# Eleven looked-up tables instead of eight, eight steps of 256 samples, and a gram on pairs of samples

## Chip, cores, metric

One core of one Trainium2 chip runs the kernel. The metric is the device time in microseconds (us) of one execution. Names of engines: PE (TensorE), ACT (ScalarE), DVE (VectorE), POOL (GpSimd), SP (SyncE).

## What is computed

A recommender's top network for 2,048 samples. Each sample has 26 ids; id f picks a row of 128 numbers from table f. Ten tables have 1,000 rows, eight 1,250, seven 12,500, and one 125,000.

```python
e = jnp.stack([tbl_0[ids[:, 0]], ..., tbl_25[ids[:, 25]]], axis=1)     # 2048 x 26 x 128
sd = jnp.einsum('bfd,bd->bf', e, r_dense_features)                     # 26 dots with the dense vector
ss = jnp.einsum('bfd,bgd->bfg', e, e)                                  # dots of all pairs, f < g kept
h = jnp.concatenate([r_dense_features, sd, ss[:, iu, ju], r_dense_features], axis=1)
h = jnp.maximum(h @ W_top1 + b_top1, 0.0)                              # 607 -> 512
h = jnp.maximum(h @ W_top2 + b_top2, 0.0)                              # 512 -> 256
y = h @ W_top3                                                         # 256 -> 1
```

With the dense vector as number 27 there are 27 vectors a sample and 351 dots.

## The kernel before

The samples are 16 tiles of 128. Four tiles make a quad (512 samples, variable `q`), two make a duo (256, variable `d`). Everything up to the dots runs once a quad, the network once a duo.

**Two ways to fetch rows.** For 18 tables POOL issues an indirect DMA for each tile and table (L228), 288 in all, into `rows`, a ring of six groups of two tables by two tiles; PE turns each gathered 128x128 tile (L463) into `vec_bank`, and ACT copies it into `vecT` (L323). `vecT` holds, for each of a quad's 512 samples, the 27 vectors side by side, with the 128 dimensions on the partitions. The other eight tables, of 1,000 rows each, are held on the chip in `parts`, split into a high and a low part (L245 and L249 on DVE, L303 on ACT) for fp32r matmuls. A matmul (L433) spreads a table's 512 ids over all partitions into `id_bank`; DVE compares them with row numbers and writes one-hot columns, 125x1024 at a time, called a pack (L260, four packs a table, 32 a quad); and PE multiplies each pack with the table (L447: two chunks of 125 rows by two parts, four matmuls of 512 columns) into `sum_bank`, which ACT copies into `vecT` (L317).

**Gram.** For each sample PE loads its 26 vectors as weights and streams 26 (L473): 512 fp32 matmuls a quad, each two records in the trace, at four column positions of 32, so that four samples run side by side. They come in halves of a tile, 128 records each. ACT copies each half out of `vec_bank` in one 128x416 copy (L332), DVE transposes in blocks of 32 (L271) and makes 26 copies (L277) that pick the 351 dots; PE turns those (L487), ACT copies them (L340).

**Network.** Three layers on 256 samples: L495 and L499 (layer 1), L509 (layer 2), L517 (layer 3) on PE, each an fp32 matmul of 256 columns with two records; L349 and L356 on ACT drain them.

**Order.** All orders are written out by hand and each engine follows its own. In stage A of a quad PE runs through packs 8 to 31, and after each pack does what the dictionaries name: transposes of gathered rows (`ROWS_AFTER`), and the network of the quad before (`LAYER1_AFTER` and so on). Then PE waits until all sums are drained, and in the gram stage it alternates a half gram with a lookup pack of the next quad (`AHEAD` = 8 of them). In the last quad the network of one duo is left from stage A and that of two more stands beside and behind the gram. DVE's and ACT's programs follow the same order; `vec_bank`, `sum_bank`, `work_bank` and `id_bank` are pairs of PSUM banks used in turn; one-hot packs have a ring of eight.

The first quad is special: tables are loaded (three raw buffers), split and looked up one after the other while the gathers already run.

Of the kernel before, what the change touches and what calls it, by code (L numbers as in the profile page):

```python
# [17 lines left out]

def build(nc, dense_t, ids, ids_t, tables, weights, y):
    fp32, fp32r, fp16, i32 = (mybir.dt.float32, mybir.dt.float32r, mybir.dt.float16, mybir.dt.int32)  # L20
    ALU, ACT = mybir.AluOpType, mybir.ActivationFunctionType

    TD, TQ = 2, 4
    DUOS, QUADS = TILES // TD, TILES // TQ
    DS, QS = TD * P, TQ * P
# [6 lines left out]
    assert all(tables[f].shape[0] == RP * c for f, c in zip(ONEHOT, CH)) and NG % 2 == 0  # L32
# [10 lines left out]
    GROUPS = NG // FG  # L43
    ROWS_RING = 6
# [3 lines left out]
    HALF = 16  # L48
    BL = 32
    PAD = BL - GC  # L50
# [6 lines left out]
    ROWS_IN_A = 15  # L57
    ROWS_AFTER, ROWS_AT_FIRST = {}, {}
    for j in range(ROWS_IN_A):
        ROWS_AFTER.setdefault(max(AHEAD, 31 - 23 * (ROWS_IN_A - 1 - j) // 12), []).append(j)  # L60
        ROWS_AT_FIRST.setdefault(max(j, 31 - 5 * (ROWS_IN_A - 1 - j) // 2), []).append(j)
    ROWS_AFTER_GRAM = {0: [15], 1: [16, 17]}
    TURN_AFTER = {3: [0], 5: [1], RING - 1: [2], RING + 1: [3]}
    PAIRS_AFTER_GRAM = {2: 0, 3: 1}
    LAYER1_AFTER = {8: (0, 0), 9: (0, 1), 11: (0, 2), 13: (0, 3), 20: (1, 0), 22: (1, 1), 24: (1, 2), 26: (1, 3)}
    LAYER2_AFTER = {14: (0, 0), 16: (0, 1), 28: (1, 0), 29: (1, 1)}
    LAYER3_AFTER = {17: 0, 31: 1}
    PAIRS_AFTER = {18: 2, 19: 3}

    LAST_HALF = 20  # L70

    VEC_USES = 2 * GROUPS + 2 * TQ

    def rows_at(q, j):
        return VEC_USES * q + {15: 17, 16: 20, 17: 21}.get(j, j)

    def gram_at(q, t, h):
        return VEC_USES * q + {0: 15, 1: 18, 2: 22, 3: 24}[t] + h

# [3 lines left out]
    def pairs_of(c, n):  # L83
        end = PAD + PAIRS - c * (c + 1) // 2
        return slice(end - 1, end - 1 - n if end > n else None, -1)
# [4 lines left out]
    with ctx:  # L90
# [15 lines left out]
        lines = sb("lines", [65, BATCH], fp16)  # L106
        idsT = lines[0:NH, :]
        y_half = [lines[32 * (h + 1):32 * (h + 1) + 1, :].bitcast(fp32) for h in range(2)]
        ids_i = vecT[0:NH, :, :].rearrange("n s v -> n (s v)")[:, 0:BATCH].bitcast(i32)
        pick = sb("pick", [NH, NH, P], fp16)  # L110
        row_f = sb("row_f", [RP, CH_MAX])
        row_i = sb("row_i", [RP, CH_MAX], i32)
        ident = sb("ident", [P, P])

        late_len = max(2 * (PAD + PAIRS) + KT * DS + 3 * BL * GC + (M1 + M2) * DS, (RAWS + HIGHS) * CH_MAX * DIM)
# [10 lines left out]
        pairs = late_view(2 * (PAD + PAIRS)).rearrange("p (t m) -> p t m", t=2)  # L126
# [27 lines left out]
        gathered = [sem(f"gathered{n}") for n in range(ROWS_RING)]  # L154
        ones_set, ident_set, pick_set = sem("ones_set"), sem("ident_set"), sem("pick_set")
        rows_numbered, row_f_set = sem("rows_numbered"), sem("row_f_set")
        ids_cast = sem("ids_cast")
# [14 lines left out]
        def _(sp):  # L172
# [12 lines left out]
            def load_x(q):  # L185
                if q >= 2:
                    sp.wait_ge(work_filled, NW * (2 * (q - 2) + 1) + W2)
                sp.dma_start(xT[:, q % 2, :], dense_t[:, q * QS:(q + 1) * QS]).then_inc(x_loaded[q % 2], 16)
# [4 lines left out]
            for n in range(RAWS, NH):  # L193
                load_raw(n)
            sp.dma_start(w_all[:], weights[:, HID1:]).then_inc(weights_loaded, 16)
# [3 lines left out]
            for q in range(1, QUADS):  # L199
                load_x(q)  # L200
            sp.wait_ge(work_drained, NW * DUOS)
            for h in range(2):
                sp.dma_start(y.rearrange("(p h t) o -> h p (t o)", p=P, h=2)[h:h + 1],
                             y_half[h].rearrange("o (p t) -> o p t", p=P)).then_inc(y_stored, 16)
            sp.wait_ge(y_stored, 32)

        @block.gpsimd
        def _(pool):
            nc.gpsimd.memset(ident[:], 0.0).then_inc(ones_set, 1)
            nc.gpsimd.memset(pick[:], 0.0).then_inc(ones_set, 1)  # L210
            nc.gpsimd.iota(row_i[:], pattern=[[1, CH_MAX]], base=0, channel_multiplier=CH_MAX
                           ).then_inc(rows_numbered, 1)
            pool.wait_ge(ones_set, 2)
            nc.gpsimd.affine_select(out=ident[:], in_=ident[:], compare_op=ALU.not_equal, fill=1.0, base=0,
                                    pattern=[[-1, P]], channel_multiplier=1).then_inc(ident_set, 1)
            nc.gpsimd.affine_select(out=pick[:], in_=pick[:], compare_op=ALU.not_equal, fill=1.0, base=0,
# [410 lines left out]
```

## Time and profile before

| | us |
|---|---|
| median of 3 runs (420.17 to 422.94) | 421.37 |
| the profiled execution | 419.49 |
| its span, first to last instruction | 417.7 |
| PE busy (5392 matmul records) | 344.3 |
| POOL busy | 278.9 |
| DVE busy | 227.9 |
| ACT busy | 182.4 |

An execution is its span and 1.8 us around it. A busy engine is one with an instruction running; for PE a matmul counts until its results have arrived, so neighbours overlap.

### The profile page before, as it was taken

The page shows a single profiled execution, that of the slowest core. Times are in us where ns is not written, and L with a number is a line of the kernel's source. Part 1 is how long each engine was busy: PE and PEld are TensorE (multiplying, and loading weights), DVE is VectorE, ACT ScalarE, POOL GpSimd, SP SyncE. Part 2 cuts the span into 40 slices and gives each one's busy share as a digit, 9 for nine tenths or more (in the row PEclk, how much of TensorE's full clock was granted, in tenths as well). Part 3 has the DMA queues.
Part 4 walks back from the last instruction along what each step waited for, and adds up shares of the span by engine and source line. Part 5 has one row for each costly group of instructions (what it writes and reads, how often), then busy time and mean ns, then how long its engine had stood idle before and what let it go on. Part 6 is the DMA issues. An engine that isn't in the chain of part 4 may idle for free.

```text
span 417.7 us, 12166 instructions
## 1 busy us (share of the span) xinstructions
PE 344.3 (82%) x5392; PEld 262.5 (63%) x5392; DVE 227.9 (55%) x579; ACT 182.4 (44%) x221; POOL 278.9 (67%) x297
## 2 busy tenths in 40 slices
PE   0667498796869999997869999996879996987995
PEld 0445375474657868865647878765658784875763
DVE  4995479327588446219686465138696460343300
ACT  2175255433145564453164555543264475443231
POOL 7777777777777777777777777777777777710000
PEclk9998578989689999999989999999989999899999
DMA  8753613222222212222212222222222122200000
GB/s 188 180 134 89 227 49 103 55 55 57 58 53 55 54 50 55 78 53 60 57 52 57 52 50 57 77 55 59 56 53 56 51 55 54 55 23 5 2 0 1
DMA packets 11740, 26.93 MB, mean 64 GB/s; under 512 B 5177, under 2 KB 5305, under 8 KB 11553
## 3 DMA queue, kind: packets, MB, share of 16 engines
q0 software_dynamic: 9216, 18.89, 17.8%
q1 hardware_dynamic: 2472, 7.27, 6.4%
q8 instruction: 42, 0.69, 0.7%
q14 instruction: 10, 0.07, 0.1%
HBM read 26.14 MB, written 0.01 MB: 63 GB/s over the span
## 4 chain that ended last, share of the span: by engine, by line
PE 57%; POOL 24%; issue 12%; ACT 4%; DMA 2%; ACTq 0%
POOL rows L228 24%; PE sum_bank L447 18%; PE vec_bank L473 12%; PE work_bank L499 9%; PE work_bank L509 6%; PE vec_bank L463 5%; PE work_bank L495 3%; ACT vecT L323 3%; PE work_bank L517 2%; PE id_bank L433 1%; DMA rows<-in_tbl,ids_all 1%; PE work_bank L487 1%; DMA ids_all<-in_ids 1%; ACT late L349 1%; ACT lines L356 0%
## 5 line engine op out<-in xcount | busy, mean ns | idle before, releaser
L228 POOL DMA_INDIRECT rows<-in_tbl,ids_all x288 | 276.1, 959 | 88.1 <-issue 86.0
L260 DVE TENSOR_TENSOR onehot<-id_bank,row_f 125x1024 fp32r<-125x1024 f32 x128 | 150.3, 1216 | 60.0 <-PE sum_bank L447 31.2
L447 PE MATMUL sum_bank<-onehot,parts 125*128 125x512 f32 x512 | 157.7, 442 | 11.7 <-ACT vecT L317 5.4
L447 PEld LDWEIGHTS sum_bank<-onehot,parts 125*128 125x128 f32 x512 | 97.6, 204 | 39.1 <-issue 15.7
L323 ACT COPY vecT<-vec_bank 128x512 f32<-128x512 f32 x72 | 84.3, 1202 | 68.9 <-PE vec_bank L463 68.1
L271 DVE STREAM_TRANSPOSE late<-late 128x832 f32<-128x832 f32 x16 | 28.7, 1792 | 96.7 <-ACT late L332 96.7
L473 PE MATMUL vec_bank<-vecT 128*26 128x26 f32 x4096 | 54.2, 195 | 20.6 <-issue 10.8
L463 PE MATMUL vec_bank<-ident,rows 128*128 128x128 f32 x288 | 48.5, 301 | 27.2 <-DMA rows<-in_tbl,ids_all 24.6
L473 PEld LDWEIGHTS vec_bank<-vecT 128*26 128x26 f32 x4096 | 45.5, 106 | 35.6 <-issue 21.8
L463 PEld LDWEIGHTS vec_bank<-ident,rows 128*128 128x128 f32 x288 | 39.0, 156 | 41.0 <-DMA rows<-in_tbl,ids_all 29.2
L349 ACT ACTIVATE late<-work_bank,w_all 128x256 f32<-128x256 f32 x48 | 22.8, 476 | 56.6 <-PE work_bank L499 37.3
L499 PE MATMUL work_bank<-late,w_all 117*128 117x256 f32 x192 | 47.1, 380 | 0.1
L332 ACT COPY late<-vec_bank 128x416 f32<-128x416 f32 x32 | 16.2, 507 | 64.8 <-PE vec_bank L473 64.8
L317 ACT COPY vecT<-sum_bank 128x512 f32<-128x512 f32 x32 | 38.6, 1227 | 6.1 <-PE sum_bank L447 6.1
L499 PEld LDWEIGHTS work_bank<-late,w_all 117*128 117x128 f32 x192 | 36.2, 190 | 6.1 <-ACT late L340 1.0
L277 DVE COPY late<-late 128x1 f32<-128x1 f32 (+25 forms) x416 | 34.0, 190 | 1.9 <-DVE late L271 0.5
L509 PE MATMUL work_bank<-late,w_all 128*128 128x256 f32 x128 | 30.1, 381 | 1.3 <-ACT late L349 1.3
L509 PEld LDWEIGHTS work_bank<-late,w_all 128*128 128x128 f32 x128 | 23.4, 189 | 5.1 <-ACT late L349 2.1
L495 PE MATMUL work_bank<-xT,w_all 128*128 128x256 f32 x64 | 19.7, 389 | 0.1
L433 PE MATMUL id_bank<-lines,pick 8*128 8x512 f16 x32 | 13.2, 419 | 5.9 <-DVE lines L281 5.9
L303 ACT CAST parts<-late 125x1024 fp32r<-125x1024 f32 x8 | 8.4, 1052 | 19.4 <-DVE late L245 19.3
L495 PEld LDWEIGHTS work_bank<-xT,w_all 128*128 128x128 f32 x64 | 10.7, 190 | 1.4 <-issue 0.2
(23 smaller groups left out, 68.4 us busy)
## 6 DMA issues: line engine op xcount, KB each, us to landing
rows<-in_tbl,ids_all POOLq DMA_INDIRECT x288
late<-in_tbl SPq DMA_DIRECT2D x8, 480.0 KB
w_all<-in_weights SPq DMA_DIRECT2D x1, 1540.0 KB, 7.9
xT<-in_dense_t SPq DMA_DIRECT2D x4, 256.0 KB, 3.1
late<-in_weights SPq DMA_DIRECT2D x1, 256.0 KB, 2.7
ids_all<-in_ids SPq DMA_DIRECT2D x1, 208.0 KB, 2.9
late<-in_tbl SPq DMA_DIRECT2D x8, 20.0 KB
vecT<-in_ids_t SPq DMA_DIRECT2D x1, 64.0 KB
```

The source lines that it names most:

```text
L228: nc.gpsimd.indirect_dma_start(rows[:, g % ROWS_RING, n, t, :], None, tables[f], bass.IndirectOffsetOnAxis(ids_all[:, TD * d + t, f:f + 1], 0)
L260: nc.vector.tensor_tensor(onehot[:, use % RING, :, :], bass.AP(got.tensor, got.offset, [got.ap[0], [0, PW], [1, QS]]), bass.AP(numbers.ten ...
L271: nc.vector.transpose(turned.rearrange("p c i -> p (c i)"), dots[:, tile % 2, :, :].rearrange("p i c -> p c i")).then_inc(tile_turned, 1)
L277: last = nc.vector.tensor_copy(pairs[:, tile % 2, pairs_of(c, c + 1)], turned[:, c, 0:c + 1])
L317: nc.scalar.copy(vecT[:, :, place(ONEHOT[n] + 1)], sum_bank[use % 2][:]).then_inc(sum_drained, 1)
L323: nc.scalar.copy(vecT[:, s0:s0 + DS, low:high_place + 1:high_place - low].rearrange("d s v -> d v s"), vec_bank[use % 2][:].rearrange("d ( ...
L447: last = nc.tensor.matmul(sum_bank[into % 2][:], parts[:, part, CH_AT[n] + c0 + c, :], onehot[:, use % RING, c, :], start=(p % PER == 0 an ...
L463: last = nc.tensor.transpose(vec_bank[into % 2][:, (n * TD + t) * P:(n * TD + t + 1) * P], rows[:, use % ROWS_RING, n, t, :], ident[:])
L473: last = nc.tensor.matmul(vec_bank[into % 2][BL * j:BL * j + GC, i * GC:(i + 1) * GC], vecT[:, s, 0:GC], vecT[:, s, 1:VECS], start=True, s ...
L495: nc.tensor.matmul(out, w1x[:, cols], xT[:, d // 2 % 2, d % 2 * DS:(d % 2 + 1) * DS], start=True, stop=False)
L499: last = nc.tensor.matmul(out, w1p[:, b, cols], pairsT[0:KP, b, :], start=False, stop=(b == KT - 1))
L509: last = nc.tensor.matmul(work_bank[use % 2][:, 0:DS], w2_sb[:, b, m * P:(m + 1) * P], h1[:, b, :], start=(b == 0), stop=(b == M1 - 1))
```

## The change

- **Tables.** Three more tables are looked up: 22 and 0 (1,000 rows) and 5 (1,250 rows, ten chunks of 125 instead of eight). Fifteen are gathered, 30 gathers for 256 samples.
- **Steps.** Everything runs in eight steps of 256 samples (`STEPS`, `DS`). A lookup matmul has 256 columns. A pack is half a table: four chunks (five for table 5), eight matmuls (ten), and there are 22 packs a step; the ring of packs is five, and `AHEAD` is 4.
- **Gather buffers.** `rows` has eight groups, a place for each group of a step. POOL waits, before it gathers a group, for PE's transposes of that group in the step before.
- **Ids.** They are fp32r on 128 partitions (`idsT`, 16 rows for each step), and `pick` is a copy of the identity, of which one column is read 128 times as weights.
- **Gram.** `vecT` has 32 places a sample, the last five zero. One matmul takes two samples: 64 weight columns (2 x 32), 52 streamed columns (2 x 26), at two column positions of 64. Of each product half is used: 128 matmuls a step in eight quarters, after every second quarter a pack of the next step. ACT takes a quarter out in four copies of 32 partitions x 208.
- **Dots.** Nine copies instead of 26 move the dots after the transpose, in blocks of three columns; the list grows from 351 to 378 places (3 x 126), the surplus with zero weights.
- **End.** The last step's network runs alone after its gram. There are four stores of `y` instead of two.

The order of samples is changed on the host, so that pairs lie side by side. The core of the diff:

```diff
-ONEHOT = [4, 6, 7, 9, 10, 15, 17, 19]
+ONEHOT = [4, 6, 7, 9, 10, 15, 17, 19, 22, 0, 5]
...
-KT = 3
-KP = PAIRS // KT
+KT, KP = 3, 126
...
+def pair_blocks():
+    blocks, at = [], 0
+    for c0, n in [(0, 2)] + [(c, 3) for c in range(2, VECS - 1, 3)]:
+        width = max(c0 + n, 3)
+        blocks.append((c0, n, width, at))
+        at += n * width
+    assert at == KT * KP
+    return blocks
...
-    PER = 4
+    assert all(tables[f].shape[0] == RP * c and c % 2 == 0 for f, c in zip(ONEHOT, CH))
+
+    PER = 2
     PACKS = PER * NH
     PW = CH_MAX // PER
-    assert all(c == CH_MAX for c in CH)
-    RING = 2 * PER
-    AHEAD = 8
+    RING = 5
+    AHEAD = 4
...
+    ROWS_AT_FIRST = {2: 0, 4: 1, 7: 2, 9: 3, 11: 4, 13: 5, 16: 6, 19: 7}
+    ROWS_AFTER = {4: 0, 5: 1, 6: 2, 7: 3, 9: 4, 11: 5, 13: 6, 15: 7}
+    TURN_AFTER = {RING - 1: 0, RING: 1}
+    PAIRS_AFTER = {5: 0, 8: 1}
+    LAYER1_AFTER = {9: 0, 10: 1, 12: 2, 13: 3}
+    LAYER2_AFTER = {15: 0, 16: 1}
+    LAYER3_AFTER = 18
...
-        rows = sb("rows", [P, ROWS_RING, FG, TD, DIM])
-        xT = sb("xT", [P, 2, QS])
-        vecT = sb("vecT", [P, QS, VECS])
+        rows = sb("rows", [P, GROUPS, FG, TD, DIM])
+        xT = sb("xT", [P, 2, DS])
+        vecT = sb("vecT", [P, DS, BL])
         parts = sb("parts", [RP, PARTS, sum(CH), DIM], fp32r)
-        onehot = sb("onehot", [RP, RING, PW, QS], fp32r)
...
+            for d in range(STEPS):
+                for j in range(GROUPS):
+                    if d:
+                        pool.wait_ge(vec_filled, rows_at(d - 1, j) + 1)
+                    for n, f in enumerate(group(j)):
+                        for t in range(TD):
+                            nc.gpsimd.indirect_dma_start(
+                                rows[:, j, n, t, :], None, tables[f],
+                                bass.IndirectOffsetOnAxis(ids_all[:, TD * d + t, f:f + 1], 0)
+                            ).then_inc(gathered[j], 16)
...
-                for c in range(GC):
-                    last = nc.vector.tensor_copy(pairs[:, tile % 2, pairs_of(c, c + 1)], turned[:, c, 0:c + 1])
+                for c0, n, width, m0 in pair_blocks():
+                    last = nc.vector.tensor_copy(
+                        pairs[:, t, m0:m0 + n * width].rearrange("p (c i) -> p c i", i=width),
+                        turned[:, c0:c0 + n, 0:width])
                 last.then_inc(pairs_set, 1)
 
...
+            nc.vector.tensor_copy(pick[:], ident[:]).then_inc(pick_set, 1)
...
+            nc.vector.memset(vecT[:, :, VECS:], 0.0).then_inc(pad_set, 1)
...
+            for d in range(1, STEPS):
                 for p in range(PACKS):
-                    set_pack(q, p)
-                    for t in TURN_AFTER.get(p, []):
-                        turn(q - 1, t)
...
-            def drain_gram(q, t, h):
-                tile, use = TQ * q + t, gram_at(q, t, h)
-                if h == 0 and tile >= 2:
-                    act.wait_ge(tile_turned, tile - 1)
+            def drain_gram(d, t, k):
+                use = gram_at(d, t, k)
+                if k == 0 and d:
+                    act.wait_ge(tile_turned, TD * (d - 1) + t + 1)
                 act.wait_ge(vec_filled, use + 1)
-                nc.scalar.copy(dots[:, tile % 2, h * HALF:(h + 1) * HALF, :],
-                               vec_bank[use % 2][:, 0:HALF * GC].rearrange("p (i f) -> p i f", f=GC)
-                               ).then_inc(vec_drained, 1)
-
-            def drain_pairs(q, t):
-                d, t2 = 2 * q + t // TD, t % TD
-                use = NW * d + t2
+                got = vec_bank[use % 2][:, 0:PART * 2 * GC].rearrange("p (i b f) -> p i b f", b=2, f=GC)
+                for j in range(4):
+                    last = nc.scalar.copy(dots[BL * j:BL * (j + 1), t, k * PART:(k + 1) * PART, :],
+                                          got[BL * j:BL * (j + 1), :, j % 2, :])
+                last.then_inc(vec_drained, 1)
...
+                row = pick[:, 16 * d + n:16 * d + n + 1]
+                nc.tensor.matmul(id_bank[use % 2][:, 0:DS], bass.AP(row.tensor, row.offset, [row.ap[0], [0, P]]),
+                                 idsT[:], start=True, stop=True).then_inc(id_filled, 1)
...
                 pe.wait_ge(pack_set, use + 1)
-                for c in range(PW):
+                for c in range(width):
                     for part in range(PARTS):
-                        last = nc.tensor.matmul(sum_bank[into % 2][:],
+                        last = nc.tensor.matmul(sum_bank[into % 2][:, 0:DS],
                                                 parts[:, part, CH_AT[n] + c0 + c, :], onehot[:, use % RING, c, :],
                                                 start=(p % PER == 0 and c == 0 and part == 0),
-                                                stop=(p % PER == PER - 1 and c == PW - 1 and part == PARTS - 1))
+                                                stop=(p % PER == PER - 1 and c == width - 1 and part == PARTS - 1))
                 last.then_inc(pack_done, 1)
...
-            def gram(q, t, h):
-                into = gram_at(q, t, h)
+            def gram(d, t, k):
+                into = gram_at(d, t, k)
                 free_vec(into)
-                for i in range(HALF):
-                    for j in range(4):
-                        s = t * P + BL * j + h * HALF + i
-                        last = nc.tensor.matmul(vec_bank[into % 2][BL * j:BL * j + GC, i * GC:(i + 1) * GC],
-                                                vecT[:, s, 0:GC], vecT[:, s, 1:VECS], start=True, stop=True)
+                for i in range(PART):
+                    for g in range(2):
+                        s0 = t * P + 2 * BL * g + 2 * (k * PART + i)
+                        last = nc.tensor.matmul(
+                            vec_bank[into % 2][2 * BL * g:2 * BL * (g + 1), 2 * GC * i:2 * GC * (i + 1)],
+                            vecT[:, s0:s0 + 2, :].rearrange("d s v -> d (s v)"), vecT[:, s0:s0 + 2, 1:VECS],
+                            start=True, stop=True)
                 last.then_inc(vec_filled, 1)
...
+            def table_step(d, p):
+                if p % PER == PER - 1:
+                    spread_ids(NH * d + p // PER + 2)
+                lookup(d, p)
...
+                pe.wait_ge(sum_drained, NH * (d + 1))
+                pe.wait_ge(x_copied, d + 1)
+                pe.wait_ge(pad_set, 1)
+                pe.wait_ge(vec_drained, rows_at(d, GROUPS - 1) + 1)
+                for t in range(TD):
+                    for k in range(QUARTERS):
+                        gram(d, t, k)
+                        if d + 1 < STEPS and k % 2:
+                            table_step(d + 1, 2 * t + k // 2)
+            for p in range(PACKS):
+                mlp(STEPS - 1, p)
```

`LAYER1_AFTER`, `LAYER2_AFTER` and `drain_last` of the kernel before hold a quad's order and go. ACT's and DVE's orders are changed like PE's: `copy_x` of a step comes after all copies of its predecessor's gram, and `drain_sum` after that.

## Rows read from the trace of the kernel before

**Rows 1.** The page: busy time of the engines, then the span in 40 slices.

```profile
PE 344.3 (82%) x5392; PEld 262.5 (63%) x5392; DVE 227.9 (55%) x579; ACT 182.4 (44%) x221; POOL 278.9 (67%) x297
PE   0667498796869999997869999996879996987995
POOL 7777777777777777777777777777777777710000
PEclk9998578989689999999989999999989999899999
```

**Rows 2.** Windows between gram starts: length; busy (count) PE, PEld, DVE, ACT, POOL; clock.

```profile
85.00:180.00 95.00, 84.90 (x1349) 65.73 (x1348) 52.91 (x140) 42.73 (x53) 71.90 (x76) 0.93 0.22 57
180.00:272.00 92.00, 82.48 (x1349) 63.83 (x1348) 53.07 (x140) 43.19 (x55) 69.50 (x74) 0.98 0.23 57
272.00:355.30 83.30, 70.76 (x1296) 54.83 (x1295) 48.25 (x136) 40.31 (x48) 62.97 (x67) 0.97 0.21 55
355.30:417.70 62.40, 51.72 (x1205) 40.58 (x1204) 15.40 (x108) 20.83 (x37) 9.46 (x10) 0.99 0.06 14
```

**Rows 3.** Two gathers on POOL from the timeline: start, duration.

```profile
10.31 0.95 POOL L228 DMA_INDIRECT rows<-in_tbl,ids_all  x1 [0.30 <-issue]
11.56 0.95 POOL L228 DMA_INDIRECT rows<-in_tbl,ids_all  x1 [0.31 <-issue]
```

**Rows 4.** Groups of instructions, 85 to 355.3 us: busy, mean ns, idle before, releaser.

```profile
L447 PE MATMUL sum_bank<-onehot,parts 125*128 125x512 f32 x384 | 114.8, 428 | 8.1 <-ACT vecT L317 5.4 <-issue 2.7
...
L473 PE MATMUL vec_bank<-vecT 128*26 128x26 f32 x3073 | 42.3, 194 | 17.3 <-issue 9.5 <-ACT vecT L323 5.5
L463 PE MATMUL vec_bank<-ident,rows 128*128 128x128 f32 x217 | 35.1, 292 | 6.1 <-DMA rows<-in_tbl,ids_all 4.0 <-ACT vecT L323 2.0
```

**Rows 5.** The chain that ended last: PE pieces back to back, start, length, records.

```profile
141.73 1.74 PE work_bank L509 x8
143.46 1.84 PE sum_bank L447 x8
...
147.79 1.14 PE sum_bank L447 x4
```

**Rows 6.** Timeline of PE: a spread of ids and a pack; four transposes, a half gram.

```profile
201.28 0.39 PE L433 MATMUL id_bank<-lines,pick 8*128 8x512 f16 x1
201.59 1.20 PE L447 MATMUL sum_bank<-onehot,parts 125*128 125x512 f32 x4
...
278.00 0.60 PE L463 MATMUL vec_bank<-ident,rows 128*128 128x128 f32 x4
278.53 2.16 PE L473 MATMUL vec_bank<-vecT 128*26 128x26 f32 x128
```

**Rows 7.** Two half grams on the timeline of PE, at either clock.

```profile
355.30 1.96 PE L473 MATMUL vec_bank<-vecT 128*26 128x26 f32 x128
...
367.11 1.27 PE L473 MATMUL vec_bank<-vecT 128*26 128x26 f32 x128
```

**Rows 8.** Windows around those two half grams.

```profile
355.20:357.20 2.00, 2.00 (x130) 1.85 (x129) 0.00 (x0) 1.21 (x1) 1.50 (x2) 0.52 0.24 61
367.00:368.40 1.40, 1.40 (x130) 1.25 (x129) 0.00 (x0) 0.48 (x1) 0.60 (x1) 1.00 0.23 59
```

**Rows 9.** ACT's copies and their durations, ns min/median/max.

```profile
L332 ACT COPY late<-vec_bank x24: 507/507/508, 87.2 to 301.2; 128x416 f32<-128x416 f32 x24
L317 ACT COPY vecT<-sum_bank x24: 1177/1242/1287, 120.7 to 351.0; 128x512 f32<-128x512 f32 x24
L356 ACT COPY lines<-work_bank x8: 604/619/678, 149.9 to 414.0; 1x256 f32<-1x256 f32 x8
```

**Rows 10.** DVE in the first quad, one table: split, then its four packs.

```profile
20.01 0.68 DVE L245 TENSOR_SCALAR late<-late 125x1024 int32<-125x1024 int32 x1
20.73 1.23 DVE L249 TENSOR_TENSOR parts<-late 125x1024 fp32r<-125x1024 f32 x1
21.87 4.61 DVE L260 TENSOR_TENSOR onehot<-id_bank,row_f 125x1024 fp32r<-125x1024 f32 x4
```

**Rows 11.** Timeline, start of the first table; end of the first quad's gathers.

```profile
7.23 0.69 DVE L245 TENSOR_SCALAR late<-late 125x1024 int32<-125x1024 int32 x1 [1.50 <-DMA late<-in_tbl]
...
84.01 1.10 PE L463 MATMUL vec_bank<-ident,rows 128*128 128x128 f32 x4 [2.54 <-DMA rows<-in_tbl,ids_all]
```

**Rows 12.** Timeline of the end: a turn on DVE, and the last duo's network from its first layer on.

```profile
388.55 1.77 DVE L271 STREAM_TRANSPOSE late<-late 128x832 f32<-128x832 f32 x1 [4.89 <-ACT late L332]
390.43 2.06 DVE L277 COPY late<-late 128x1 f32<-128x1 f32 x26
...
401.19 1.57 PE L499 MATMUL work_bank<-late,w_all 117*128 117x256 f32 x6
```

More of the change, by code:

```diff
@@ L55, in build, with rows_at, gram_at, group @@
     NW = W3 + 1
[L57 to L78, printed above, removed]
+    ROWS_AT_FIRST = {2: 0, 4: 1, 7: 2, 9: 3, 11: 4, 13: 5, 16: 6, 19: 7}
[5 more added lines that the diff above has]
+    LAYER3_AFTER = 18
+    VEC_USES = GROUPS + QUARTERS * TD
+    def rows_at(d, j):
+        return VEC_USES * d + j
+    def gram_at(d, t, k):
+        return VEC_USES * d + GROUPS + QUARTERS * t + k
     def place(v):
         return VECS - 1 - v
-    def pairs_of(c, n):
-        end = PAD + PAIRS - c * (c + 1) // 2
-        return slice(end - 1, end - 1 - n if end > n else None, -1)
+    def group(j):
+        return GATHERED[FG * j:FG * (j + 1)]
     ids_v = ids.rearrange("(p t) f -> p t f", t=TILES)
@@ L198, in _ @@
             sp.dma_start(w1x2, weights[:, 0:HID1]).then_inc(w1x2_loaded, 16)
[L199 to L205, printed above, removed]
+            for d in range(2, STEPS):
+                load_x(d)
@@ L319, in drain_rows, with copy_x @@
-            def drain_rows(q, j):
-                use, s0 = rows_at(q, j), j // GROUPS * DS
-                low, high_place = (place(GATHERED[FG * (j % GROUPS) + n] + 1) for n in range(FG))
+            def copy_x(d):
+                act.wait_ge(x_loaded[d % 2], 16 * (d // 2 + 1))
+                if d:
+                    act.wait_ge(vec_filled, gram_at(d - 1, TD - 1, QUARTERS - 1) + 1)
+                nc.scalar.copy(vecT[:, :, place(0)].rearrange("d (g i b) -> d g b i", b=2, i=BL),
+                               xT[:, d % 2, :].rearrange("d (g b i) -> d g b i", b=2, i=BL)).then_inc(x_copied, 1)
@@ L322, in drain_rows, with drain_sum @@
+            def drain_sum(d, n):
+                use = NH * d + n
+                act.wait_ge(pack_done, PER * use + PER)
+                nc.scalar.copy(vecT[:, :, place(ONEHOT[n] + 1)], sum_bank[use % 2][:, 0:DS]).then_inc(sum_drained, 1)
+            def drain_rows(d, j):
+                use = rows_at(d, j)
+                spots = [place(f + 1) for f in group(j)]
+                step = spots[1] - spots[0] if len(spots) == 2 else 1
                 act.wait_ge(vec_filled, use + 1)
-                nc.scalar.copy(vecT[:, s0:s0 + DS, low:high_place + 1:high_place - low].rearrange("d s v -> d v s"),
-                               vec_bank[use % 2][:].rearrange("d (v s) -> d v s", v=FG)
+                nc.scalar.copy(vecT[:, :, spots[0]:spots[-1] + 1:step].rearrange("d s v -> d v s"),
+                               vec_bank[use % 2][:, 0:len(spots) * DS].rearrange("d (v s) -> d v s", s=DS)
@@ L399, in _ @@
+                if p == LAYER3_AFTER:
+                    drain_y(d)
             for n in range(HIGHS):
                 set_high(n)
-            for q in range(QUADS):
-                if q:
-                    copy_x(q)
+            for d in range(STEPS):
+                if d:
+                    copy_x(d)
                 for p in range(PACKS):
-                    if q == 0 and p % PER == 0 and p // PER + HIGHS < NH:
+                    if d == 0 and p % PER == 0 and p // PER + HIGHS < NH:
@@ new lines, in _ @@
+                    rows_after = ROWS_AFTER if d else ROWS_AT_FIRST
+                    if p in rows_after:
+                        drain_rows(d, rows_after[p])
+                    if d:
+                        drain_mlp(d - 1, p)
+                    elif p == 1:
+                        copy_x(0)
+                for t in range(TD):
+                    for k in range(QUARTERS):
+                        drain_gram(d, t, k)
+            for p in range(PACKS):
+                drain_mlp(STEPS - 1, p)
@@ L427, in spread_ids @@
             def spread_ids(use):
[L428 to L429 removed]
+                d, n = use // NH, use % NH
+                if d >= STEPS:
                     return
@@ L494, in layer1 @@
                 cols, out = slice(m * P, (m + 1) * P), work_bank[use % 2][:, 0:DS]
-                nc.tensor.matmul(out, w1x[:, cols], xT[:, d // 2 % 2, d % 2 * DS:(d % 2 + 1) * DS], start=True, stop=False)
+                nc.tensor.matmul(out, w1x[:, cols], xT[:, d % 2, :], start=True, stop=False)
                 if m == 0:
```

324 lines of the change are left out of this document (115 added, 209 removed).

## Prediction

> **What bounds the kernel now.** I read the page first. PE is busy 82% of the span and POOL 67%, but POOL's slices are flat at 7 up to its end near 366 us, and PE's are at 9 from the middle on [rows 1]. So two engines are candidates, and the average says of neither that it sets the pace. POOL's rows look idle for a quarter of the time, yet the idle piece is the 0.30 us of issue between two gathers: one starts every 1.25 us [rows 3]. 36 gathers for 256 samples are 45.1 us, 288 are 360 us.
>
> Then the windows between the starts of the grams. The three full quads last 95.0, 92.0 and 83.3 us [rows 2]; POOL needs 90.2 for each. The third is shorter than POOL's need, since POOL had run ahead, and it leaves one duo's last network work for the end: 52 records of 0.217 us (8 in 1.74 us [rows 5]), 11.3 us. With it the third would be 94.6. Per 256 samples that is 47.5, 46.0 and 47.3 us, mean 46.9, while PE waits only 4.0 us for gathers in all three quads [rows 4]. So in the middle of this kernel **PE is the bound, and POOL stands 1 to 2 us behind it**. POOL alone bounds only the first quad: the first gram starts at 85.0, right behind the 60th gather [rows 11]. In the middle, fewer gathers by themselves give back next to nothing, and more PE work costs its full length.
>
> **First step.** The start is now of 256 samples. POOL is done with its 30 gathers at 4 + 37.6 + 2.5 = 44 us. DVE comes later: a table costs 1.9 us of splitting (20.01 to 21.87) and packs of 1.15 us (four in 4.61) [rows 10]. Two packs a table: 4.2 us, eleven of them 46.2, and 1.0 more for table 5 with its 25% longer work. Starting at 7.2 [rows 11], DVE ends at 54.4; clearing the five empty places (1,536 elements, about 1.3 us, going by 1.15 for 1,024), the last lookup and its drain run to about 57. First gram at **57 us instead of 85**.
>
> **PE's work in a step.** Against the 46.9 us of 256 samples now:
> - Lookups. 64 records of 512 columns become 180 of 256, 41% more columns. Streaming, eight records took 1.84 us, 230 ns each; a pack that stands alone took 1.14 [rows 5]. Busy time per pack is 114.8/96 = 1.20, of which some 0.17 (0.39 less 0.23) is the last result's way and overlaps: 1.03. A new pack has eight records of half the columns, which I also put at 1.03; table 5 adds four records, 0.5. 22 x 1.03 + 0.5 = 23.2 against 16.5: **+6.7**. Bounds: a record of 128 weight columns was never seen under 110 ns (four transposes in 0.60 with a last one of 0.27 [rows 6]), which gives 180 x 0.11 = 19.8 and no entry cost, +3.3; and a fixed cost that doubles with the records, 123 ns each, gives 25, +8.5.
> - Ids. Four spreads of 0.31 (201.28 to 201.59 [rows 6]) become eleven of half the columns, 0.19 each: **+0.8**.
> - Transposes. Six fewer at 0.12: **-0.7**. Waits for gathers go: 4.0 us over 5.8 duos, **-0.7**.
> - Gram. Now it is busy 14.1 us a quad and idle 3.2 on "issue" inside it (9.5 in three quads [rows 4]); less the overlap of eight results, 1.4, that is 15.9, or 8.0 a duo. One half ran at a granted clock of 0.52, the 1.2 GHz level, and took 1.96 us; one at 1.00, 2.4 GHz, took 1.27 [rows 7, 8]: (1.27 - 0.19)/32 = 34 ns for a round of four records, 4.3 us a duo. So 3.7 of the 8.0 are bubbles and entries. The new round is of two records, with 64 weight columns and 52 streamed ones each, and there are 128 rounds a step, as many as before. Streaming takes 52 x 0.85 = 44 ns (1.74 us for 8 x 256 columns), the load about half of 110, 55. If the two overlap, the round is 55: 7.0 us a step, and with half as many instructions half the bubbles and entries, 1.8: 8.8, **+0.8**. Bounds: 44 ns a round, -0.6; load and stream one after the other, 99 ns, +6.5.
> - Seams. They come every 256 samples now, not every 512. ACT takes a quarter out in four copies. 128x416 took 507 ns [rows 9]; 32x208 costs between half of that and all of it, and I take 0.35, 1.4 us a quarter, 11.2 a step. PE has 8.8 of gram and four packs, 4.1, beside them: 12.9, so ACT is covered. Behind the last quarter come ACT's 1.4, the copy of x and the first sum's (half of 1.2 each [rows 9]), 2.7 in all, less the pack that PE has, 1.0: a wait of 1.7, where 2.7 a quad stand now (5.4 in two [rows 4]), 1.35 a duo. Ahead of the gram PE waits for the last sum, 0.85, twice as often, +0.4; the turn on DVE (1.8, and about 1.1 for nine copies instead of 2.06 for 26 [rows 12]) ends just as PE wants the pack behind it, +0.3. **+1.1**.
>
> Step: 46.9 + 6.7 + 0.8 - 0.7 - 0.7 + 0.8 + 1.1 = **54.9 us**.
>
> **Beside the path.** POOL needs 37.6 a step and a group's buffer is free when PE has turned it, some 50 us before it is wanted again. DVE has 22 packs (25.8), two turns (5.8): 32. ACT: eleven sums of 0.62, fifteen tables' rows at half of 1.2, 11.2 for the gram, 5 for network and pairs: 33. The stride of ACT's writes grows from 27 to 32 floats; 256 elements written in steps of 8 floats took 619 ns and 512 in steps of 27 took 1242 [rows 9], nearly the same per element, so I give it nothing. All are under 54.9.
>
> **End.** The last gram has no lookups beside it and goes by ACT: 0.9 + 8 x 1.43 = 12.4. Then the turn, 1.8 + 1.1, its three transposes and their copy, 1.0; then the network alone, which takes 417.7 - 401.2 = 16.5 [rows 12]. 32.8 in all.
>
> **Sum.** 57 + 7 x 54.9 + 32.8 = 474.1 of span, and 1.8 around it: **475.9 us**, against 419.5 of the profiled execution and 421.4 of the median, which lies 0.5% above; I don't correct for that. About 1% is what a measurement of this kernel can tell from no change. As a check: the same form for the kernel before, to break even, asks for (419.5 - 1.8 - 57 - 32.8)/7 = 46.8 us a step, just what 256 samples take now.
>
> **Rivals.**
> - *Load and stream in turn.* The gram's weights go to the columns that are in use, and a round is 99 ns: (99 - 55) x 128 = 5.6 us a step more than mine, 475.9 + 8 x 5.6 = 521. For it: nothing in the row of a round says how much of a 64-column load is hidden. Against: 26-wide rounds in turn would take 22 + 22 = 44 ns (streaming 26 x 0.85, loading 26/128 of 110), a half 1.60 us, and 1.27 was seen. Chance 0.08. The Trainium skill, "TensorE: Matmul & The Clock Gate", in Part 3, "The mechanism" and what follows it, says that a weight load overlaps a running matmul only where their row groups differ; here all matmuls use all rows, and by that rule this rival would hold. The trace disagrees with it for the 32-column positions. The same page's section on LDWEIGHTS has a load take its number of columns over 1.2 GHz, 53 ns for 64; my bound of 55 from the transposes agrees, and the sum would be 2 us less by it.
> - *ACT's small copies.* If a 32x208 copy costs what 128x416 does, ACT needs 16.2 us in the gram stage against PE's 12.9: 3.3 us a step and 5 at the end, 475.9 + 23 + 5 = 504. PE's gram matmuls would be seen waiting for L332's successor. Chance 0.09.
> - *PE gets rid of its bubbles* (the other side). Matmul records fall from 5,392 to 4,280; POOL no longer presses, and the orders may fit without a seam. With lookups at 110 ns without entry (-3.4), the gram at 44 ns and no bubble (-3.2), the added seam waits gone and 0.9 of today's with them (-2.0), a step is 46.3, the end 31: 57 + 324 + 31 + 1.8 = 414. It decides from 46.8 us down, so all three have to come together. Chance 0.04; that they come nearly, within 1%, 0.03.
> - *POOL stays the bound* because of the gathers' waits on row groups: then 37.6 a step would show, less than PE's own work whatever the groups do. Chance nil.
>
> Mine has 0.76 with its own spread. At its low end lookups at 110 ns (-3.4) and half of the seams (-1) give 50.5 a step, 445; at its high end 123 ns (+1.8) and copies of 0.45 us (+1), 57.7, 495. The range goes from 441 to 508, which takes in ACT's rival and leaves out the first one and the fast side. Slower 0.93, same 0.03, faster 0.04.
>
> **What the changed kernel's profile would show.** The first gram at 57 us; later ones 54 to 55 apart; PE busy above 85% from there on, with POOL idle for long stretches on its waits for PE's transposes. 1,440 lookup records that follow each other at 115 ns; gram quarters of some 1.1 us; ACT's gram copies near 350 ns; gathers landed long before their transposes. Wrong would be: periods under 50 us (then a 256-column record is cheaper than half of a 512-column one, or today's 46.9 held waits that I took for work), or PE waiting in the gram stage (then ACT's copies are the bound).

## Result and profile after

The changed kernel takes 450.19 us (median of 10 runs, 448.22 to 451.63) against 421.06 (10 runs, 418.97 to 423.03): 1.070 times as long, 95% interval 1.0665 to 1.0727. The forecast was 475.9 with a range of 441 to 508. It went the forecast way, by about half as much: 29 us instead of 55. The profiled execution took 448.54, its span 446.7.

The page of the changed kernel, the lines that answer to [rows 1]:

```profile
PE 397.5 (89%) x4280; PEld 368.5 (82%) x4280; DVE 276.0 (62%) x364; ACT 244.4 (55%) x500; POOL 233.3 (52%) x248
PE   1867798999899998999899998999989998999866
POOL 6777877777667732777057740777137760000000
PEclk9998699999999998999989998999989999999969
```

POOL now has holes (the 0 and 3 in its slices) and PE is at 8 and 9 from the sixth slice to the last gram. The windows from gram start to gram start, as in [rows 2] but a step of 256 samples each, and the end:

```profile
57.40:107.40 50.00, 47.41 (x535) 44.29 (x535) 33.56 (x45) 29.10 (x61) 37.80 (x41) 1.00 0.22 57
107.40:157.40 50.00, 47.42 (x535) 44.27 (x535) 31.63 (x43) 29.10 (x61) 35.80 (x39) 1.00 0.22 54
157.40:208.90 51.50, 48.95 (x535) 45.80 (x535) 31.80 (x43) 29.17 (x61) 28.99 (x32) 0.97 0.16 42
...
363.50:413.20 49.70, 47.15 (x535) 44.00 (x535) 27.47 (x39) 29.06 (x61) 2.84 (x3) 1.00 0.03 7
413.20:446.70 33.50, 23.70 (x314) 19.16 (x314) 5.57 (x20) 14.75 (x41) 0.00 (x0) 0.89 0.01 1
```

The reader sees the three terms of the sum apart. The first gram starts at 57.4 (forecast 57, before 85.0), the piece from the last gram on takes 33.5 (forecast 32.8). The seven steps between take 50.8 in the mean, (413.2 - 57.4)/7, where the forecast had 54.9. Seven times 4.1 is 28.5 us, and the forecast missed the profiled execution by 27.4: the error lies in the steps, and the two ends take back 1.1. Three steps have a mean clock of 1.00 and last 50 us, four have 0.97 and last 51.5.

The groups of instructions from 57.4 to 413.2 us, as in [rows 4]:

```profile
L423 PE MATMUL sum_bank<-onehot,parts 125*128 125x256 f32 x1260 | 184.4, 293 | 13.2 <-ACT vecT L321 11.3 <-issue 1.9
...
L339 ACT COPY late<-vec_bank 32x208 f32<-32x208 f32 x224 | 72.5, 324 | 22.0 <-PE vec_bank L449 18.0 <-issue 1.3
...
L449 PE MATMUL vec_bank<-vecT 128*64 128x52 f32 x1794 | 58.4, 222 | 5.5 <-ACT vecT L321 5.5
```

1,260 lookup records are seven steps of 22 packs: 1.20 us busy a pack, the same as a pack of the kernel before (114.8/96). The gram (L449) waits for nothing but ACT; its "issue" of [rows 4] is gone. The timeline of PE at one seam:

```profile
218.50 2.08 PE L449 MATMUL vec_bank<-vecT 128*64 128x52 f32 x64
220.50 0.38 PE L407 MATMUL id_bank<-idsT,pick 128*128 128x256 f32 x1
220.72 1.11 PE L423 MATMUL sum_bank<-onehot,parts 125*128 125x256 f32 x8
223.72 1.66 PE L423 MATMUL sum_bank<-onehot,parts 125*128 125x256 f32 x8 [1.88 <-ACT vecT L321]
```

Two quarters take 2.08, less the last result's 0.22 that is 1.86 for 32 rounds: 58 ns a round. Then the seam: a pack, a wait of 1.88 us for ACT, and the next pack takes 1.66 instead of 1.11.

### The profile page after: what moved, and what is told of

Same layout as the page of the kernel before. It is cut to its first block, busy times and chain, and to the rows that moved or that the text cites. A ratio compares the mean times of both kernels' runs of the same rounds, so it can differ in the third digit from the quotient of the medians.

```text
span 446.7 us, 10084 instructions
## 1 busy us (share of the span) xinstructions
PE 397.5 (89%) x4280; PEld 368.5 (82%) x4280; DVE 276.0 (62%) x364; ACT 244.4 (55%) x500; POOL 233.3 (52%) x248
## 4 chain that ended last, share of the span: by engine, by line
PE 78%; ACT 8%; POOL 6%; issue 3%; DMA 2%; DVE 1%; DVEq 0%; ACTq 0%
PE sum_bank L423 36%; PE vec_bank L449 12%; PE work_bank L476 10%; POOL rows L226 6%; PE work_bank L486 6%; PE vec_bank L439 6%; ACT late L339 5%; PE work_bank L472 3%; PE id_bank L407 3%; ACT vecT L321 2%; PE work_bank L494 2%; DMA rows<-in_tbl,ids_all 2%; PE work_bank L464 1%; ACT vecT L315 1%; DMA ids_all<-in_ids 1%
## 5 line engine op out<-in xcount | busy, mean ns | idle before, releaser
L226 POOL DMA_INDIRECT rows<-in_tbl,ids_all x240 | 232.5, 969 | 133.3 <-issue 70.1
L261 DVE TENSOR_TENSOR onehot<-id_bank,row_f 125x1024 fp32r<-125x1024 f32 (+1 forms) x176 | 210.1, 1242 | 112.1 <-PE id_bank L407 112.1
L423 PE MATMUL sum_bank<-onehot,parts 125*128 125x256 f32 x1440 | 215.4, 297 | 23.9 <-ACT vecT L321 14.3
L423 PEld LDWEIGHTS sum_bank<-onehot,parts 125*128 125x128 f32 x1440 | 194.1, 200 | 29.7 <-issue 14.8
L339 ACT COPY late<-vec_bank 32x208 f32<-32x208 f32 x256 | 82.9, 324 | 23.7 <-PE vec_bank L449 19.3
L321 ACT COPY vecT<-sum_bank 128x256 f32<-128x256 f32 x88 | 53.1, 620 | 51.2 <-PE sum_bank L423 51.0
L449 PE MATMUL vec_bank<-vecT 128*64 128x52 f32 x2048 | 67.0, 222 | 7.1 <-ACT vecT L321 5.5
L449 PEld LDWEIGHTS vec_bank<-vecT 128*64 128x64 f32 x2048 | 62.6, 138 | 12.2 <-ACT vecT L321 7.1
L355 ACT ACTIVATE late<-work_bank,w_all 128x256 f32<-128x256 f32 x48 | 22.8, 476 | 67.7 <-PE work_bank L476 42.6
L476 PE MATMUL work_bank<-late,w_all 126*128 126x256 f32 x192 | 48.1, 387 | 0.0
L272 DVE STREAM_TRANSPOSE late<-late 128x832 f32<-128x832 f32 x16 | 28.5, 1784 | 31.6 <-ACT late L339 31.6
L476 PEld LDWEIGHTS work_bank<-late,w_all 126*128 126x128 f32 x192 | 37.1, 194 | 5.8 <-ACT late L346 0.4
L486 PEld LDWEIGHTS work_bank<-late,w_all 128*128 128x128 f32 x128 | 23.2, 190 | 3.6 <-ACT late L355 1.0
```

What stands on the lines that cost most here:

```text
L226: nc.gpsimd.indirect_dma_start(rows[:, j, n, t, :], None, tables[f], bass.IndirectOffsetOnAxis(ids_all[:, TD * d + t, f:f + 1], 0)).then_i ...
L261: nc.vector.tensor_tensor(onehot[:, use % RING, 0:width, :], bass.AP(got.tensor, got.offset, [got.ap[0], [0, width], [1, DS]]), bass.AP(nu ...
L321: nc.scalar.copy(vecT[:, :, place(ONEHOT[n] + 1)], sum_bank[use % 2][:, 0:DS]).then_inc(sum_drained, 1)
L339: last = nc.scalar.copy(dots[BL * j:BL * (j + 1), t, k * PART:(k + 1) * PART, :], got[BL * j:BL * (j + 1), :, j % 2, :])
L423: last = nc.tensor.matmul(sum_bank[into % 2][:, 0:DS], parts[:, part, CH_AT[n] + c0 + c, :], onehot[:, use % RING, c, :], start=(p % PER = ...
L449: last = nc.tensor.matmul(vec_bank[into % 2][2 * BL * g:2 * BL * (g + 1), 2 * GC * i:2 * GC * (i + 1)], vecT[:, s0:s0 + 2, :].rearrange("d ...
```

## Experiments

Twelve kernels ran, each in three rounds beside the kernel before, which took 421.0, 421.1 and 420.2 us in the three groups of four.

**1. The kernel before without later gathers (b_nogather).**

```diff
-            for g in range(DUOS * GROUPS):
+            for g in range(2 * GROUPS):
...
-                pe.wait_ge(gathered[use % ROWS_RING], 16 * FG * TD * (use // ROWS_RING + 1))
+                pe.wait_ge(gathered[use % ROWS_RING], 16 * FG * TD * min(use // ROWS_RING + 1, 2 * GROUPS // ROWS_RING))
```

> The kernel before, with the gathers of the first quad only: POOL issues 72 instead of 288, and later quads turn whatever lies in the buffers. Theory 1 (PE sets the pace after the first quad, its bubbles inside the gram come from the number of instructions): only the waits for gathers go, 0.7 us a duo, 415 to 418 us. Theory 2 (PE sets the pace, but the bubbles come from the gathers' traffic beside it): the half grams take 1.27 instead of about 1.9 us and the 'issue' waits of L473 vanish, 2 to 3.5 us a duo, 395 to 405. Theory 3 (POOL sets the pace): PE's own work without any pause, about 41 us a duo, under 385.

413.5 us, ratio 0.982 (0.978 to 0.986). POOL does nothing in three quarters of the kernel, and the time falls by 7.5 us. Between gram starts the three quads take 94.7, 91.5 and 79.3 us, 0.3, 0.5 and 4.0 less than in [rows 2]. So PE did set the pace, as the first theory says, and only in the third quad did the gathers hold it up; the time is a little under the theory's 415 to 418. The gram's bubbles (its idle "issue" time) are still there, from 85 to 350.5 us:

```profile
L473 PE MATMUL vec_bank<-vecT 128*26 128x26 f32 x3039 | 35.7, 193 | 22.1 <-issue 16.2 <-ACT vecT L323 5.5
```

Busy and "issue" together are 51.9 us, and 51.8 in [rows 4]: the same time for the same matmuls, with more of it counted as idle. The gathers' traffic doesn't make the pauses.

**2. The changed kernel without later gathers (a_nogather).** `for d in range(STEPS)` of the gathers became `range(1)`, and the transposes wait for the first step's only.

> The changed kernel, with the gathers of the first step only (30 instead of 240). Theory 1 (PE alone sets its pace): within 1% of the changed kernel, 446 to 450 us. Rival (POOL's traffic or waits on the row groups still cost something in each step): 1 us a step or more, under 442.

449.8 us, ratio 1.068 (1.064 to 1.073): no difference. POOL costs the changed kernel nothing.

**3. Eight looked-up tables in the new form (a_8tab).** The schedule is laid out again for 16 packs and nine groups:

```diff
-ONEHOT = [4, 6, 7, 9, 10, 15, 17, 19, 22, 0, 5]
+ONEHOT = [4, 6, 7, 9, 10, 15, 17, 19]
...
-    ROWS_AFTER = {4: 0, 5: 1, 6: 2, 7: 3, 9: 4, 11: 5, 13: 6, 15: 7}
+    ROWS_AFTER = {4: 0, 5: 1, 6: 2, 7: 3, 8: 4, 10: 5, 11: 6, 13: 7, 14: 8}
...
```

> The changed kernel with the eight looked-up tables of the kernel before: 18 tables gathered in nine groups, 16 packs a step, everything else (steps of 256, pair gram, ids, copies) as changed. Theory 1 (the three tables' lookups, 6.7 us of PE a step, are what makes it slower): PE needs 50.8 - 6.3 - 0.5 - 0.7 + 0.6 = 43.9 us a step, POOL 45.1 and takes over; 4 + 288 x 1.253 + 2.5 = 367 for the last gather and about 35 behind it, 402 to 408. Rival (it is the 256-column steps, the pair gram or the seams, not the tables): 425 us or more.

406.1 us, ratio 0.965 (0.961 to 0.969). The rest of the change, taken together, is a gain of 15 us; the three tables cost 44 and turn it into a loss. One of its steps:

```profile
147.24:191.90 44.66, 42.78 (x489) 39.85 (x488) 24.30 (x37) 28.83 (x59) 33.84 (x36) 0.96 0.22 58
```

**4. The old gram in the changed kernel (a_oldgram).** ACT copies a half out at once, and a pack follows each half.

```diff
...
-                    for g in range(2):
-                        s0 = t * P + 2 * BL * g + 2 * (k * PART + i)
...
+                    for j in range(4):
+                        s = t * P + 2 * BL * (j // 2) + 2 * (k * PART + i) + j % 2
+                        last = nc.tensor.matmul(vec_bank[into % 2][BL * j:BL * j + GC, i * GC:(i + 1) * GC],
+                                                vecT[:, s, 0:GC], vecT[:, s, 1:VECS], start=True, stop=True)
```

> The changed kernel with the gram of the kernel before: one sample a matmul at four column positions, 26 weight and 26 streamed columns, two half tiles of 128 records each, one ACT copy of 128x416 a half. Theory 1 (bubbles follow the number of instructions): a half takes about 1.9 us again, as long as two quarters now, 447 to 452. Theory 2 (bubbles need gathers at the same time, and POOL rests a third of the time here): halves of 1.3 to 1.9, 435 to 445. Theory 3 (no bubbles in this order of work): halves of 1.27, 3 us a step less, and 0.9 less behind ACT's last copy, 418 to 425.

442.8 us, ratio 1.055 (1.049 to 1.061): 7.4 us less than the changed kernel. The bubbles are back with the small matmuls. First a line of the waits from 57 to 400 us (total, times, longest), then a half gram on PE's timeline:

```profile
PE vec_bank L447 <- issue: 19.8, 21, 1.4
```

```profile
212.05 1.20 PE L447 MATMUL vec_bank<-vecT 128*26 128x26 f32 x120
214.36 0.25 PE L447 MATMUL vec_bank<-vecT 128*26 128x26 f32 x8 [1.11 <-issue]
```

120 records in 1.20 us, then 1.11 us of nothing, then the last eight. The total is in the range of the second theory, but experiment 1 speaks against its reason, and the totals of this pair mix the gram with what ACT does at the seam; experiment 10 parts them.

**5. The seam, first try (a_seam).** On ACT only; `copy_x` and the last quarter's copies go from their old places to these:

```diff
...
+                    if d and p == 1:
+                        act.wait_ge(vec_filled, gram_at(d - 1, TD - 1, QUARTERS - 1) + 1)
                     if p % PER == PER - 1:
                         drain_sum(d, p // PER)
+                    if d and p == 1:
+                        drain_gram(d - 1, TD - 1, QUARTERS - 1)
+                    if d and p == 9:
+                        copy_x(d)
...
```

> The changed kernel; on ACT alone the order behind the gram is altered: the first sum of the new step is drained ahead of the last quarter's four copies, and x is copied at pack 9. Theory 1 (the seam, where PE waits 1.9 us a step for ACT and the granted clock then falls to 0.97 in the mean of a step, is a cost of the step's end): 1.9 us a step go, 437 us, and if the clock dip goes with them up to 1.5 more, 427. Rival (the wait only moves, to the turn on DVE or to the next bank): 446 to 450.

449.7 us, ratio 1.067 (1.062 to 1.073): nothing. The first theory fell in this form. PE's timeline at the seam shows where the wait went:

```profile
221.25 2.21 PE L428 MATMUL sum_bank<-onehot,parts 125*128 125x256 f32 x16
...
227.67 1.51 PE L428 MATMUL sum_bank<-onehot,parts 125*128 125x256 f32 x8 [1.93 <-DVE onehot L261]
```

The pack behind the gram follows at once, two packs later PE waits 1.93 us for DVE: on DVE the one-hot pack stands behind the second turn (its transpose and the nine copies), which waits for ACT's copies of the last quarter.

**6. Both waits at once (a_seam2).** a_seam, with the second turn behind pack 8 and the network two packs later:

```diff
-    TURN_AFTER = {RING - 1: 0, RING: 1}
-    PAIRS_AFTER = {5: 0, 8: 1}
-    LAYER1_AFTER = {9: 0, 10: 1, 12: 2, 13: 3}
+    TURN_AFTER = {4: 0, 8: 1}
+    PAIRS_AFTER = {5: 0, 10: 1}
+    LAYER1_AFTER = {11: 0, 12: 1, 14: 2, 15: 3}
...
```

> a_seam, where the wait of 1.9 us a step had moved from ACT's drain to the one-hot pack behind the second turn on DVE; now that turn stands behind pack 8 instead of pack 5, and the network two packs later. Theory 1 (two waits of equal length stood side by side at the seam, and each hid the other): both are off the path, 1.9 us a step and up to 1.5 of the clock dip behind it go, 427 to 437 us. Rival (a third thing stands there, or the wait moves to the ring of five packs): 444 or more.

427.5 us, ratio 1.017 (1.010 to 1.023): 22.7 us less than the changed kernel, with the same work on every engine. A step is 48.0 and PE is busy for all but 0.7 of it:

```profile
104.60:152.60 48.00, 47.32 (x537) 44.28 (x537) 31.82 (x43) 28.80 (x61) 36.42 (x39) 1.00 0.22 57
```

What went is 1.9 us of waiting a step and, in four of the seven, 1.5 of slower matmuls behind it: all seven steps now show a granted clock of 1.00 (2.4 GHz), where four of those with the wait show 0.97. DVE's half of the move wasn't run without ACT's.

**7. and 8. Eight tables with the seam (a_8tab_seam, a_8tab_seam2).** The edits of 5 and of 6 on a_8tab.

> Eight looked-up tables as in a_8tab, with the same altered order on ACT. There the steps last 44.65 us, and 36 gathers take 45.1. Theory 1 (POOL sets the pace at eight tables): the order is worth nothing in the steps, 402 to 406 us. Rival (PE still does, with its 1.9 us of waiting): 390 to 395.

> The same two moves with eight looked-up tables. Theory 1 (POOL, 36 gathers at 1.25 us, sets the pace there): 403 to 406 us, and PE's wait is for gathers now. Rival (PE): 392 to 397.

406.6 us (0.965, 0.960 to 0.970) and 408.3 (0.971, 0.965 to 0.978), a little over the 402 to 406 and 403 to 406 of the first theory, and far from the rival's times. The same two moves that gave 22.7 us at eleven tables give nothing here; with both, the kernel is even 2.1 us slower than a_8tab, for a reason that isn't shown. In this order the three tables cost 19 us (427.5 less 408.3), not 44. PE has 3 us in hand in a step of 45.0 and waits for gathers:

```profile
148.50:193.50 45.00, 42.07 (x487) 38.26 (x486) 24.35 (x37) 28.67 (x59) 34.03 (x37) 1.00 0.21 57
```

```profile
PE vec_bank L444 <- DMA rows<-in_tbl,ids_all: 15.2, 20, 1.1
```

That is POOL's pace, 36 x 1.253 = 45.1 (one gather and its issue, [rows 3]).

**9. Nine tables with the seam (a_9tab_seam, a_9tab_seam2).** Table 22 is looked up too; 34 gathers, 18 packs a step.

> Nine looked-up tables (22 as well), 17 gathered, 18 packs a step, with the altered order on ACT. POOL needs 34 x 1.253 = 42.6 us a step, PE 44.65 + 2.1 + 0.2 - 0.2 less up to 3.4 of seam: 43.4 to 46. Theory 1: POOL and PE near each other, 57 + 7 x 43.5 + 33 + 2 = 396 to 402, the fastest version. Rival (PE had nothing in hand at eight tables and the order gives nothing): 416.

> The same two moves with nine looked-up tables; a_9tab_seam took 411.0 us with 1.9 us a step waiting for the pack behind the turn. PE then needs 45.4 - 1.9 = 43.5 or less, POOL 42.6: 392 to 399 us, the fastest correct version. Rival (as for a_seam2): 406 or more.

411.0 us (0.977, 0.971 to 0.982), over its forecast like a_seam and for the same reason, and 403.9 (0.960, 0.954 to 0.966), the fastest that does all the work. The forecast of 392 to 399 was 5 us too low mostly for one place, the step behind the first gram; the six later ones take 44.0 each, against 43.5 or less.

```profile
54.00:105.00 51.00, 46.52 (x501) 42.37 (x501) 26.05 (x38) 28.15 (x59) 38.55 (x41) 0.93 0.22 57
105.00:149.00 44.00, 43.27 (x502) 40.06 (x501) 26.69 (x39) 28.55 (x60) 33.29 (x36) 1.00 0.21 57
```

The step behind the first gram takes 51: the gathers have no lead there (PE waits 4.4 us for them), and the clock is at 0.93.

**10. The old gram with the seam out of the way (a_oldgram_seam2).**

> a_seam2 with the gram of the kernel before (one sample a matmul, one copy a half). With the seam out of the way this compares the two grams by what PE needs alone. Theory 1 (the pair gram saves PE some 1 us a step, 8.0 against 9.0, and loses it again by its four copies at the seam): this one is 5 to 9 us slower than a_seam2. Rival (the old gram is the better one everywhere): as fast as a_seam2 or faster.

437.7 us, ratio 1.043 (1.035 to 1.050), 10.2 over a_seam2, just above the 5 to 9 of the first theory. Now the pair gram is the better one, and "issue" stands again in front of the small matmuls (57 to 360 us):

```profile
PE vec_bank L452 <- issue: 16.8, 18, 1.7
```

The trace of experiment 4 says more about these pauses. Its last gram runs alone, with no lookup pack and no gather beside it, and has the longest of them. Here are PE's timeline, and the data moved from 403.5 to 418.6 us, in 40 slices and by queue:

```profile
405.60 2.34 PE L447 MATMUL vec_bank<-vecT 128*26 128x26 f32 x255 [0.68 <-ACT vecT L321]
410.08 1.25 PE L447 MATMUL vec_bank<-vecT 128*26 128x26 f32 x128 [2.14 <-issue]
413.81 1.70 PE L447 MATMUL vec_bank<-vecT 128*26 128x26 f32 x128 [2.48 <-issue]
417.26 0.20 PE L447 MATMUL vec_bank<-vecT 128*26 128x26 f32 x1 [1.75 <-issue]
```

```profile
GB/s 43 0 0 0 0 0 0 0 0 0 0 43 0 0 0 0 0 0 0 0 43 0 0 0 0 0 0 0 0 0 43 0 0 0 0 0 0 0 0 43
q8 instruction: 5, 0.08, 2.3%
```

The only traffic is five blocks of instructions, 16 KB each, which start in the slices at 403.5, 407.7, 411.1, 414.8 and 418.2 us, 3.4 to 4.2 apart. A whole run has 50 of them for 12,656 matmul and load records of PE (the changed kernel 34 for 8,560, the kernel before 42 for 10,784), so one block holds about 255. A half gram of small matmuls is 128 matmuls and 128 loads, one block. PE works it off in 1.25 to 1.7 us and then stands until 2.3 to 2.6 us after the next block has begun to come. It breaks off after 255 records, one before the second half is done, so this is no wait for a free bank. The changed kernel needs half as many records for its gram, and its last gram, 10.5 us long, had one block arrive in it and no such pause.

**11. The price of a lookup record (a_highonly).** The low parts are not multiplied:

```diff
-                    for part in range(PARTS):
+                    for part in range(1):
...
```

> The changed kernel without the low part's lookup matmuls: each chunk is multiplied with the high part of its table only, 90 records of 256 columns a step fewer; one-hots, ids and all else stay. Theory 1 (PE sets the pace, and such a record costs what it takes in a row, 118 ns): 10.6 us a step less, 40.2, still over POOL's 37.6; about 376 us. Rival (a record costs only its 107 ns of streaming and part of it hides in waits): 385 or more; if another engine were the bound: over 430.

380.9 us, ratio 0.905 (0.901 to 0.909), between the two forecasts. A step at full clock:

```profile
140.70:182.00 41.30, 37.88 (x445) 33.76 (x445) 31.54 (x43) 28.56 (x61) 31.24 (x34) 1.00 0.22 58
```

PE's busy time falls from 47.41 to 37.88 for 90 records: 106 ns each, not 118. The step falls by 8.7, since PE's idle time grows from 2.6 to 3.4 us. The price of one more lookup record is thus just under the 110 ns of the prediction's low bound.

## Why the prediction was right, and where it was off

- *What bounds the kernel.* PE in the middle, POOL 1 to 2 us a duo behind it: shown by experiment 1 for the kernel before (POOL idle, and 7.5 us less in all) and by 2 for the changed one (POOL idle, and no less). POOL takes over at eight tables in the new form (7 and 8).
- *First step, end.* 57.4 and 33.5 against 57 and 32.8. The last gram goes by ACT's copies, as forecast. The start is 28 us shorter, with half as many samples in it, and the loss is all in the steps, 50.8 us where 46.8 would have broken even. (The five empty places are 1,280 elements, not 1,536; clearing them took 1.12 us.)
- *Lookups.* 184.4 us over 154 packs is 1.20, less 0.17 of overlapping results 1.03 a pack, as forecast. Table 5's longer packs are in this mean, where the forecast had them 0.5 on top: a step's lookups took 22.6 us, not 23.2. They carry the sign. Experiment 3 gives the price of the three tables as a whole, 44 us, and the rest of the change, taken together, made the kernel faster; in the order of experiments 6 and 8 they cost 19, and eleven tables are still 1.7% slower than the kernel before. (The upper bound of 25 us needs 2.9 of entry costs beside its 180 x 0.123, which the sum doesn't write out.)
- *The gram's round.* Load and stream overlap: 58 ns a round, 55 forecast, 99 in the rival. ACT's small copy takes 324 ns, 350 forecast, 507 in the rival. Both rivals fell on one row each. By the rule of the Trainium skill in "TensorE: Matmul & The Clock Gate", Part 3, that a weight load overlaps running matmuls only where the row groups differ, a round would be 99; at 64 columns the trace, with 58, disagrees with it again. (The same part also has loads pulled ahead into a background buffer; whether that is what happens here, no run shows.)
- *The step that failed* is the base of the step's sum together with "Seams". I took the 46.9 us of a duo whole and added 1.1 for more frequent seams, and so carried the old order's waits into a new order. The windows show it. Between gram starts the old kernel's PE was idle for 10.1, 9.5 and 12.5 us a quad [rows 2]. Without the gram's own "issue" (9.5 in all) and the waits for gathers (4.0) [rows 4], which other terms of the sum had, 18.6 are left, 3.1 a duo. With 1.1 more I forecast 4.2, and the changed kernel has 18.0 in seven steps, 2.6: this is 1.6 of the 4.1 us that a step came out shorter. What went is in [rows 4]: 7.5 us of waits for ACT's copies of gathered rows (transposes no longer stand in the gram stage), 5.4 for its sums and 2.7 of "issue" ahead of L447. What stands now is 11.3 and 5.5 for ACT's sums, and 1.9. The prediction named this as a way to be wrong, waits taken for work, with periods under 50 us as its sign; they came out at 49.7 to 51.6.
- *The rest.* 1.2 us are the gram: 8.3 us a step less four results' overlap, 7.6, against 8.8. I had halved the bubbles with the number of instructions; they went wholly. Experiments 4 and 10 show that it is the small matmuls that bring them, and 1 that it isn't the gathers. 0.6 are the lookups. The 0.7 that are left are not assigned; the old windows had a granted clock of 0.93 to 0.98 [rows 2], the new ones 0.97 to 1.00, and the base of 46.9 was taken with the old one.
- *How much of it was luck.* The sign wasn't, as experiments 3 and 6 show. That 450 lies inside the range was in part: its low end stood for lookups at 110 ns and half of the seams, and what made the steps shorter was mostly waits and bubbles that were no longer there.
- *The fast rival* asked for all waits gone and lookups at 110 ns; a_seam2 had nearly all waits gone and 48.0 us a step, 47.3 of them busy, still over the 46.8 it needed. So with eleven tables PE's work alone is too long.
- *What I didn't foresee*: the wait at the seam was 1.9 us as worked out (1.7), but I gave it no effect on the clock, and I saw only ACT's half of it. DVE's turn stood beside it: with ACT's half moved away, PE waited for DVE as long (13.5 us in seven steps).

Shown by runs is that the pauses follow the small matmuls, and neither the gathers nor the lookup packs. That they are waits for instructions is read from one trace, where each pause ends behind a new block (experiment 10); no run changed the supply of instructions alone.

## To carry to other kernels

When two engines are within a few per cent of each other, moving work from one to the other pays until they meet. Here, of eight, nine and eleven looked-up tables in the same order, nine was best (408.3, 403.9 and 427.5 us; POOL needs 42.6 and PE 43.3 a step with nine; ten wasn't tried), and eleven overshot it by 4 us a step. Add a forecast up from an engine's own work and then its waits one by one; a period of the old order contains waits that the new one need not have. When a wait is taken away and nothing changes, look at the timeline for the one of equal length beside it before giving up the idea. And when very many tiny instructions pause without a cause, count the instructions, and look at when their blocks arrive.

## What the runs showed of the hardware

- 128 small fp32 matmul records (26 weight and 26 streamed columns) and their loads run at 8.5 ns a record undisturbed, but they stopped for up to 1.9 us at a time without gathers (b_nogather), and for up to 2.5 us without gathers and lookup packs (the last gram of a_oldgram, where blocks of 16 KB of instructions came 3.4 to 4.2 us apart). The pair gram, with half as many records, had no such pause in the changed kernel, and four of at most 0.2 us in a_highonly, where the packs beside it are half as long.
- A wait of 1.9 us on PE in a stretch that is otherwise full was followed in four of seven steps by a granted clock of 0.97 in the mean of the step, packs of 1.66 instead of 1.11 us behind the wait, and a step 1.5 us longer. In a_seam2, without the wait, all seven steps show 1.00.
- ACT's copies of gathered rows (128x512) took 1202 ns in the mean with steps of 27 floats in `vecT` and 1096 with steps of 32. No run changed the step alone. The groups by shape, before and after:

```profile
L323 ACT COPY vecT<-vec_bank 128x512 f32<-128x512 f32 x72 | 84.3, 1202 | 68.9 <-PE vec_bank L463 68.1
```

```profile
L328 ACT COPY vecT<-vec_bank 128x512 f32<-128x512 f32 x56 | 61.4, 1096 | 14.8 <-PE vec_bank L439 14.8
```
